# Two CT loads per conv over 16 partitions, the bias on ScalarE, one of four shifted-row copies on ScalarE

**Profiler page.** How to read it: one execution, slowest core, us unless ns; L and a number is a source line. 1 busy time by engine, 2 the same in 40 slices (tenths; PEclk the granted TensorE clock), 3 DMA queues, 4 the chain that set the end, 5 groups by cost and what they waited for, 6 DMA issues and landing times.

```text
span 989.2 us, 27175 instructions; the slowest of 8 cores (981.3 to 989.2 us)
## 1 busy us (share of the span) xinstructions
PE 779.1 (79%) x11810; PEld 455.1 (46%) x11810; DVE 695.1 (70%) x1084; ACT 435.9 (44%) x670; POOL 367.2 (37%) x363
## 2 busy tenths in 40 slices
PE   0687766887877998767899887598787899886887
PEld 0266323463334646334466642346443464643445
DVE  5899487656657755768788948765774875476676
ACT  0786664422226442222578647452232644222253
POOL 0769696153314200111479408705331420011142
PEclk9999787999989999999899979799998999999999
DMA  8032410113441011664147000011343101135305
GB/s 268 13 119 71 133 67 0 62 61 108 121 105 45 1 55 47 209 189 127 22 137 227 2 1 1 0 62 42 129 122 104 44 1 62 33 119 138 105 22 171
DMA packets 50502, 82.72 MB, mean 84 GB/s; under 512 B 5328, under 2 KB 33744, under 8 KB 49360
## 3 DMA queue, kind: packets, MB, share of 16 engines
q1 hardware_dynamic: 50384, 80.98, 27.5%
HBM read 31.06 MB, written 13.11 MB: 45 GB/s over the span
## 4 chain that ended last, share of the span: by engine, by line
PE 47%; DVE 20%; DMA 10%; issue 9%; SPq 8%; ACT 3%; POOL 2%; DVEq 0%; ACTq 0%; POOLq 0%
PE PS L1499 11%; PE PS L1581 8%; DMA CT<-QKV 7%; SPq L525 5%; DVE CT L1078 5%; PE PS L1616 4%; PE PS L1683 3%; PE PS L1449 3%; PE PS L1433 3%; PE PS L1523 2%; PE PS L1692 2%; PE PS L1420 2%; PE PS L1386 2%; SPq L495 2%; DMA QA<-OQ 2%
## 5 line engine op out<-in xcount | busy, mean ns | idle before, releaser
L1581 PE MATMUL PS<-CT,CW 64*32 64x512 f16 x5760 | 187.8, 396 | 44.5 <-DVE CT L1078 43.7
L1078 DVE COPY CT<-CT 32x2176 f16<-32x2176 f16 x192 | 160.2, 834 | 44.7 <-DMA CT<-QKV 39.4
L677 POOL TENSOR_TENSOR OQ<-OQ,DN 128x512 f32<-128x512 f32 x24 | 32.5, 1354 | 355.5 <-ACT DN L870 355.5
L1581 PEld LDWEIGHTS PS<-CT,CW 64*32 64x32 f16 x5760 | 83.0, 94 | 122.8 <-issue 73.2
L1499 PE MATMUL PS<-XN,W 128*128 128x512 f16 x528 | 115.3, 379 | 1.9 <-DVE QKV L1088 0.9
L1088 DVE SCALAR_TENSOR_TENSOR QKV<-PS,QKV 128x512 f16<-128x512 f32 x96 | 65.3, 689 | 49.0 <-ACT QKV L843 49.0
L843 ACT ACTIVATE QKV<-PS 128x512 f16<-128x512 f32 x96 | 56.9, 598 | 71.8 <-PE PS L1499 66.9
L1499 PEld LDWEIGHTS PS<-XN,W 128*128 128x128 f16 x528 | 51.1, 98 | 65.2 <-DVE QKV L1088 1.9
L672 POOL TENSOR_SCALAR X<-X,VEC 128x512 f32<-128x512 f32 x32 | 57.4, 1810 | 52.0 <-DVE QKV L1088 52.0
L863 ACT ACTIVATE KTb<-PS 128x512 f32<-128x512 f32 x32 | 19.0, 595 | 101.2 <-PE PS L1523 101.2
L1433 PE MATMUL PS<-QS_SPLIT,PD 128*128 128x512 f32 x192 | 59.1, 444 | 4.3 <-DVE QS_SPLIT L1060 4.3
(11 more groups left out here) (175 smaller groups left out, 1547.5 us busy)
## 6 DMA issues: line engine op xcount, KB each, us to landing
CT<-QKV SPq DMA_DIRECT2D x192, 144.5 KB
XN<-in_x SPq DMA_DIRECT2D x16, 512.0 KB, 6.7
X<-in_x SPq DMA_DIRECT2D x4, 2048.0 KB, 10.8
QA<-OQ SPq DMA_DIRECT2D x64, 128.0 KB, 4.0
out_y<-X SPq DMA_DIRECT2D x16, 512.0 KB, 4.6
CW<-wc_split SPq DMA_DIRECT2D x48, 160.0 KB, 2.9
WPA<-in_wpa SPq DMA_DIRECT2D x16, 128.0 KB, 3.1
wc_split<-CW SPq DMA_DIRECT2D x24, 80.0 KB, 2.1
```

Of the source, the lines that this page charges most:

```text
L1078: V.tensor_copy(CT[low + 32:low + 64, m, :, h, 0:NB * WP], CT[low:low + 32, m, :, h, WP:(NB + 1) * WP]).then_inc(s_cth, 1)
L1581: last = MM_(PS[32 * g:32 * g + 32, 2 * m + R, :].rearrange("p (b w) -> p b w", w=W), CW[64 * R:64 * R + 64, n % CWR, g % 2, a, dx, :], mv ...
```

**Timings so far.**

- median of 3 runs: 993.77 us (993.21 to 999.1)
- profiled execution: 990.99 us
- its span, slowest core: 989.2 us (cores 981.3 to 989.2)
- granted TensorE clock, mean of that core: 0.939
- busy, share of the span: PE: 779.1 us, 79%
- DVE: 695.1 us, 70%
- ACT: 435.9 us, 44%
- POOL: 367.2 us, 37%
- chain that ended last: PE 47%, DVE 20%, DMA 10%, issue 9%, SyncE's queue 8%

**Reference program.**

```python
x = x + L0(_gn(x), ...)
x = x + L1(_gn(x), ...)

def L1(x, w_qkv, w_dw, w_pw, w_proj, bn_gamma, bn_beta, bn_mean, bn_var):
    qkv = conv1x1(x, w_qkv)                                  # 768 channels
    dw = conv_general_dilated(qkv, w_dw, padding=2, feature_group_count=768)   # 5x5
    agg = einsum('goi,bgihw->bgohw', w_pw, dw.reshape(B, 96, 8, H, W))
    t = concatenate([qkv, agg], axis=1).reshape(B, 64, 24, hw).transpose(0, 1, 3, 2)
    q, k, v = relu(t[..., :8]), relu(t[..., 8:16]), pad(t[..., 16:], 1.0)
    out = q @ (k^T v)
    out = out[..., :-1] / (out[..., -1:] + 1e-15)
    proj = conv1x1(out as 512 channels, w_proj)
    inv = bn_gamma / sqrt(bn_var + 1e-5)
    return proj * inv + (bn_beta - bn_mean * inv)
```

**Modification.** The loads of CT: two DMAs per conv, each from 16 partitions of QKV to the 64 middle partitions of CT, in place of four from 8 partitions to 32 each. The first row tile's upper rows are now copied down from partitions 32 to 63, and the order of channels in the weights follows. The low half of the second row tile (partitions 96 to 127) is copied by ScalarE. The bias moves from GpSimd to ScalarE.

```diff
-    place = 4 * (r // 32) + r % 4
+    place = 4 * (r // 32) + 2 * (r % 32 // 16) + r % 2
...
-            return W1F[:, k, q * TY * P:(q + 1) * TY * P].rearrange("p (b g c) -> p b c g", g=4, c=D1)
+            return W1F[:, k, q * TY * P:(q + 1) * TY * P].rearrange("p (b g c) -> p b c g", g=2, c=D1)
...
 @block.sync
-                    load(WPD[32 * q:32 * q + 32, pair, :],
-                         wpd[pair, 32 * q:32 * q + 32, :].rearrange("(g c) n -> c g n", g=4), s_loadp)
+                    for g in range(2):
+                        load(WPD[32 * q + g:32 * q + 32:2, pair, :],
+                             wpd[pair, 32 * q:32 * q + 32, :].rearrange("(r g c) n -> g r c n", r=2, g=2)[g], s_loadp)
...
-                    for R in range(2):
-                        sp.dma_start(wc_d[2 * m + e, 64 * R:64 * R + 64, :],
-                                     split_slot(m)[0][64 * e:64 * e + 64, 4 * R * GCOL:4 * (R + 1) * GCOL]
+                    for half in range(2):
+                        low = 64 * e + 32 * half
+                        quarters = wc_d[2 * m + e].rearrange("(a r) f -> r a f", a=4)
+                        sp.dma_start(quarters[:, 1:3, :] if half == 0 else quarters[:, 0:4:3, :],
+                                     split_slot(m)[0][low:low + 32, :].rearrange("r (a f) -> r a f", a=2)
                                      ).then_inc(s_wc[m % RING], 16)
...
-                        for g in range(4):
-                            src = QKV[32 * q + g:32 * q + 32:4, ty, :, :, :, :]
-                            low = 64 * (g // 2)
-                            sp.dma_start(CT[low:low + 32, n % 2, g % 2, :, :].rearrange("p h x -> p (h x)"),
-                                         src.rearrange("c t h b w -> c t (h b w)")).then_inc(s_ct[n % 2], 16)
+                        for g in range(2):
+                            sp.dma_start(CT[32:96, n % 2, g, :, :].rearrange("p h x -> p (h x)"),
+                                         QKV[32 * q + g:32 * q + 32:2, ty, :, :, :, :].rearrange("c t h b w -> c (t h b w)")
+                                         ).then_inc(s_ct[n % 2], 16)
 @block.gpsimd
-                gate(pool, s_h1, (img + 1) * KT * (NC - len(BY_DVE)))
-                gate(pool, s_h1v, (img + 1) * KT * len(BY_DVE))
...
-                    if pair == 0:
-                        pool.wait_ge(s_plo, pp * TY * NC + TY * NC)
                     for s in range(SLOTS):
-                        if pair == 0 and s < KT * NC:
-                            xs = X[:, s % KT, s // KT * C:(s // KT + 1) * C]
-                            pool.tensor_scalar(xs, xs, VEC[:, 8, s % KT:s % KT + 1], None, ALU.add).then_inc(s_bias, 1)
 @block.scalar
+            def lower_rows(pp, n):
+
+                m = n % 2
+                act.wait_ge(s_ct[m], (pp * (CONVS // 2) + n // 2 + 1) * 32)
+                act.activation(CT[96:128, m, :, 1, 0:NB * WP], CT[64:96, m, :, 1, WP:(NB + 1) * WP], ACT.Copy).then_inc(s_cta, 1)
...
                     for u in range(DU):
+                        if u == DU - 1:
+                            for n in range(2):
+                                lower_rows(pp, n)
...
                     for s in range(SLOTS):
                         n = s // 2
+                        if pair == 0 and s < KT * NC:
+                            xs = X[:, s % KT, s // KT * C:(s // KT + 1) * C]
+                            act.activation(xs, xs, ACT.Identity, bias=VEC[:, 8, s % KT:s % KT + 1]).then_inc(s_bias, 1)
...
+                        if s % 2 == 1 and n + 2 < CONVS:
+                            lower_rows(pp, n + 2)
 @block.vector
             def lower_rows(pp, n):
 
                 m = n % 2
-                dve.wait_ge(s_ct[m], (pp * (CONVS // 2) + n // 2 + 1) * 64)
+                dve.wait_ge(s_ct[m], (pp * (CONVS // 2) + n // 2 + 1) * 32)
                 for h in range(2):
-                    for low in (0, 64):
-                        V.tensor_copy(CT[low + 32:low + 64, m, :, h, 0:NB * WP],
+                    for to, low in ((0, 32), (96, 64)):
+                        if h == 1 and to == 96:
+                            continue
+                        V.tensor_copy(CT[to:to + 32, m, :, h, 0:NB * WP],
                                       CT[low:low + 32, m, :, h, WP:(NB + 1) * WP]).then_inc(s_cth, 1)
 @block.tensor
-                        pe.wait_ge(s_cth, 4 * (pp * CONVS + n) + 2 * ch + 2)
+                        pe.wait_ge(s_cth, 3 * (pp * CONVS + n) + ch + 2)
+                        if ch == 1:
+                            pe.wait_ge(s_cta, pp * CONVS + n + 1)
```

More of the change, by code:

```diff
@@ L202, in spread @@
         def spread(q, k):
-            return W1F[:, k, q * TY * P:(q + 1) * TY * P].rearrange("p (b g c) -> p b c g", g=4, c=D1)
+            return W1F[:, k, q * TY * P:(q + 1) * TY * P].rearrange("p (b g c) -> p b c g", g=2, c=D1)
         def spread_half(q, h, k):
-            return W1S[:, q, h, k, :].rearrange("p (b c g) -> p b c g", c=D1, g=4)
+            return W1S[:, q, h, k, :].rearrange("p (b c g) -> p b c g", c=D1, g=2)
         def split_slot(m):
@@ L326, in two_layers @@
         s_cth = sem("s_cth")
+        s_cta = sem("s_cta")
         s_conv = sem("s_conv")
@@ L468, in _ @@
             for q in range(PAIRS):
-                sp.wait_ge(s_w1f, 4 * KT * (q + 1))
+                sp.wait_ge(s_w1f, 2 * KT * (q + 1))
                 sp.dma_start(w1_d[q], W1S[:, q, :, :, :].rearrange("p h k n -> p (h k n)")).then_inc(s_w1s, 16)
@@ L853, in _ @@
                                        scale=MX[0:TP, 1, 1:2]).then_inc(s_dk, 1)
+                    if pair == 0:
+                        act.wait_ge(s_h1, (img + 1) * KT * (NC - len(BY_DVE)))
+                        act.wait_ge(s_h1v, (img + 1) * KT * len(BY_DVE))
                     for s in range(SLOTS):
                         n = s // 2
+                        if pair == 0 and s < KT * NC:
+                            xs = X[:, s % KT, s // KT * C:(s // KT + 1) * C]
+                            act.activation(xs, xs, ACT.Identity, bias=VEC[:, 8, s % KT:s % KT + 1]).then_inc(s_bias, 1)
                         for what, q, h in slot_steps(s):
@@ L1670, in _ @@
                 if img == 0:
-                    pe.wait_ge(s_loadp, 16 * (1 + PAIRS * QUADS))
+                    pe.wait_ge(s_loadp, 16 * (1 + PAIRS * QUADS * 2))
                 pe.wait_ge(s_sm, img * 5 + 5)
```

**After the run.** Change in run time: +2.8%.

The changed kernel takes 1023.09 us (median of 4 runs, 1017.04 to 1029.99) against 995.34 us before (median of 4 runs): ratio 1.0277, 95% interval 1.0199 to 1.0355. It is slower, by 2.0 to 3.6%, on the other side of the forecast of 972 us and outside its range of 952 to 998.

The account below looks back on a forecast made before the run. No engine full; the ring of two CT buffers sets the conv stages' pace. Per stage some 4 us by the three-conv round, about 3 from late loads, less 2 for bias; four give about 22: 972 us, range 952 to 998.

Parts of the forecast that it names:

- where ScalarE would stand, and behind what: Behind conv n's eviction ScalarE waits 3.7 us for n+2's load, then copies for 2; K copy and Ln wait behind.
- forecast of the copy, 2.0 to 2.2 us: ScalarE's added copy of 2,176 elements, estimated from 0.63 us for 512 elements and 1.05 for 1,024.
- the sum along that path: ScalarE's path through three convs: 2 x 3.7 us plus about 13.5 of copies, turns and matmuls, some 21 against 22.
- some 5 us off each of the four conv stages: Each conv stage: some 4 us from the three-conv round, about 3 where loads land late, less 2 for bias on average.
- the load would land 3.7 us after the end of a conv instead of 5.1: CT loads: two issues instead of four take 1.45 us off each, about 3.7 us instead of 5.1 from conv end to landing.
- three convs on ScalarE's path would take 21 us: In the conv stages, two load waits of 3.7 us plus about 13.5 us of work: some 21 us against 22 now.
- its term of 2 us per stage: Pair 0's sixteen bias operations on ScalarE, about 0.6 us each: about 4 us per image, 2 per stage on average.
- the strongest way to the other side: Loads still take 5 us as neighbouring gathers share the queue: ScalarE's path 24 us per three convs, kernel about 1005 us.
- slack: Unsized deduction from sixteen times the excess of 24 over 22 us per three convs, in the case giving about 1005 us.
- what VectorE and the loads give: In the conv stages VectorE loses one copy of 0.72 us per conv; each load loses 1.45 us of issues.

**Why the prediction was wrong.**

**The main cause.** The change put ScalarE's copy of shifted rows at the end of its work for conv n, for conv n + 2, whose load starts only when conv n ends. In 39 of its 48 copies ScalarE waited for the load (116.2 us in all, up to 4.9 at a time), and two short operations behind it in ScalarE's order, the copy of K and the Ln, came late for the very next matmuls: TensorE waited 85 us for them, against under 5 before. With that copy alone moved from VectorE in the kernel before, it took 1035.40 us, 4.2% more than before; with the changed kernel's copy moved one conv later in the same queue, it took 950.22 us instead of 1023.09, with the same busy time on ScalarE. The Trainium skill, page "PSUM — Partial Sum Buffer", section "Engine vs sequencer instructions", calls the queues of ScalarE, VectorE and GpSimd strict FIFO; by that rule an operation whose inputs are ready still waits, and the trace agrees: in the changed kernel one transpose of K had ended by 264 us, and ScalarE, which stood until 267.8 for the load and then copied shifted rows, came to it at 270.5.

**Right: where ScalarE would stand, and behind what.** The prediction named this wait, and both operations that would be late. Its forecast of the copy, 2.0 to 2.2 us, met 2.01. What failed was the sum along that path, and so the sign of the whole: the prediction took some 5 us off each of the four conv stages (it adds them up to 22; four times 5 is 20). On the core whose page was shown before, the conv matmuls of the four stages stretched over 87.7, 85.8, 84.2 and 85.9 us, and now over 99.9, 92.4, 95.9 and 89.2, 34 us more in all.

**Wrong: the load would land 3.7 us after the end of a conv instead of 5.1.** This is the step that failed. It kept the 2.93 us that the landing took behind the begin of the last issue, and took the 1.45 us of two saved issues off what stood in front of it. Issues did shrink, to about 0.6 us each, but a load still landed 5.0 us after the conv's end (262.80 to 267.82) and 4.9 the next time, where the kernel before took 5.1; with gathers of the attention's output (the DMAs QA<-OQ) issued behind it, the load of 289.71 took 6.7. The two saved issues had not been in the way: in the kernel before, issues began at 212.66 us and bytes moved from 214.0 on, 0.8 us before the last of the four issues began; in the changed kernel they moved from 1.2 us after the first issue on. In the kernel before, over 2.5 us of a load and the start of the weights behind it, the first line gives the rate of all DMA traffic and the second the queue's packets, MB and share of the 16 engines' time:

```profile
DMA packets 237, 0.51 MB, mean 204 GB/s; under 512 B 37, under 2 KB 161, under 8 KB 237
...
q1 hardware_dynamic: 237, 0.51, 59.6%
```

The changed kernel, over 2.5 us of the same load:

```profile
DMA packets 250, 0.53 MB, mean 211 GB/s; under 512 B 45, under 2 KB 171, under 8 KB 250
...
q1 hardware_dynamic: 250, 0.53, 90.0%
```

Half as much again of the engines' time is taken, at no higher rate. In stretches with hardly anything but a load of CT in them it was 211 GB/s at 59% before (215 to 217 us) and 188 at 94% in the changed kernel (277.5 to 279 us). At 188 to 211 GB/s the 578 KB of a load are 2.7 to 3.1 us, an estimate, and two issues fewer take nothing off them. Why the rate does not rise is not shown. The Trainium skill, page "SBUF — State Buffer", section "Door 1: The DMA port swizzle", has a rule that fits: a DMA's bandwidth goes by how many of the 16 ports of SBUF its partitions reach, and by its formula for the port any aligned 32 partitions reach eight. Both forms of the load read the same 32 partitions. From the 435 GB/s that the skill's page "DMA: Bandwidth & Descriptors", section "Specifications", has for 16 ports, eight would carry 218, an estimate; the traces have 188 to 211. No run here read the channels from other partitions, so the ports stay a likely cause and not a shown one.

**Wrong with it: three convs on ScalarE's path would take 21 us.** The forecast was 2 x 3.7 us of loads plus 13.5 us of work, and about 1.8 us of bias in pair 0 (each image has two stages, and the bias is added in the first, pair 0), 22.8 in all, against 22 before. In the changed kernel the ends of convs 2, 5 and 8 (the issues behind them start at 233.96, 262.80 and 289.71) lie 28.8 and 26.9 us apart; before, the same rounds took 25.5 and 21.6. Of the 4.1 us that the shorter round is over the forecast, the two loads make 2.5 (5.0 + 4.9 - 2 x 3.7); sixteen such rounds in the kernel would be 40 of the 51 us between 972 and 1023, an estimate. The bias took 0.7 and 1.3 us on the path, 0.2 over the forecast. Most of the rest is the clock, of which the prediction had no term: behind a wait of 4.5 us for the copy of K, the second half of a conv took 3.2 us instead of 1.7. The same is clearer on core 5 of the changed kernel. There TensorE waited 7.0 us for the copy of K, until 259.6, and the granted clock was 0.50 (1.2 GHz) in the 3 us of matmuls that followed (start and end us, length, busy us of TensorE, of its weight loads, VectorE, ScalarE and GpSimd; granted clock, DMA share, GB/s):

```profile
259.60:262.60 3.00, 2.97 (x80) 1.51 (x88) 2.14 (x5) 0.59 (x1) 0.00 (x0) 0.50 0.00 0
```

A half conv of 56 matmuls behind either gap took 3.19 us where it takes 1.73 at full clock, so each cost about 1.5 us more than itself. The kernel before had some such stretches too (0.50 from 290 to 293 us), and only the added ones count: on the core whose page was shown before, TensorE's busy time rose from 779.1 to 787.8 us, for the same 11,810 matmuls, and the span from 989.2 to 1014.7. Most of what the change cost there was thus TensorE standing, not its clock.

The bias may have cost more than its term of 2 us per stage, an average over stages with it and without: on that core the two stages with the bias grew by 12.2 and 11.7 us, the two without it by 6.6 and 3.3. No run had the copy in this place and the wide loads without the bias, so this is not shown.

**Half right: the strongest way to the other side.** The prediction gave it as loads that still take 5 us, 24 us per three convs, and 1005 us. Its condition held, but not only where gathers shared the queue: the load issued at 274.99 had none behind it and took 4.9 us. Its time was 18 us short of the 1023 measured. Its own sum, 2 us times sixteen on top of 994, gives 1026; the "slack" that brought this down to 1005 had no number behind it. That 1026 is near is in part luck, as a measured round was 26.9 and not 24 us and the clock behind the gaps was not in it either.

**Right, but small: what VectorE and the loads give.** With only the wider loads the kernel took 982.47 us (ratio 0.9803), a gain of about 2%: VectorE's waits for loads fell from 39.4 to 17.6 us, and TensorE's for shifted rows from 43.7 to 20.8. As a load by itself landed no sooner, the gain came some other way, which stays open; in the chain of waits SyncE's queue went from 8% to 5%. That the copies matter too shows only once ScalarE does not wait: with wide loads and the bias on ScalarE, the kernel took 985.35 us with all four copies on VectorE, and 950.22 with one of the four on ScalarE in the later place.

**What to carry to other kernels.**

Where an engine takes its work in order, an instruction that waits for a transfer belongs at the point where the transfer has landed, not where its buffer comes free; everything placed behind it inherits the wait. Before work is moved to an idle engine, list what follows it in that engine's order and who needs that next: a busy share of 44% says how much room there is, not where. And before a transfer is given a shorter time for having fewer issues, see whether its bytes over its landing time already run at one rate.

**What the runs showed of the hardware.**

- In 2.5 us with loads of CT from 16 source partitions each the DMA engines were 90.0% busy at 211 GB/s, with loads from 8 partitions each 59.6% at 204 GB/s: a rise in the engines' busy share with no rise in rate.
- Filling gaps paid twice. With the copy in the later place the first conv stage ran at a granted clock of 1.00 on all eight cores (77 us on core 5, TensorE busy 66.74), against 0.92 on that core before (88 us, busy 70.93). Gaps are not all that lowers the clock: on the slowest core of the changed kernel it was 0.81 with TensorE busy throughout, ahead of the first conv stage.

```profile
192.00:197.00 5.00, 5.00 (x21) 2.08 (x20) 2.25 (x4) 1.79 (x3) 0.00 (x0) 0.81 0.66 150
```

- ScalarE's copy of 32 x 2176 f16 took 2.01 us where VectorE's took 0.72 (medians). Of two kernels that differ in it alone, the one with the copy on ScalarE, in the later place, took 950.22 us and the one with it on VectorE 985.35: ScalarE had the time.
